# Early loads, a reordered fill, convolution edges from PSUM, and inverse transforms without transposes, in a fused attention-and-FFN kernel on one core

## The chip, the core and the metric

One core of a Trainium2 chip (trn2). The time is device microseconds of one execution of the whole kernel; the times of several executions are given as their median. The kernel uses TensorE (PE, with PEld for its weight loads), VectorE (DVE), ScalarE (ACT), GpSimd (POOL) and the queue of SyncE (SP), which issues all loads and stores.

## The reference

Eight sequences of 256 positions with 256 channels, all in float32; one layer of a long-convolution attention and one of a routed FFN, each followed by a layer norm. For one sequence:

```python
q, k, v = u @ Wq.T + bq, u @ Wk.T + bk, u @ Wv.T + bv
q, k = dwconv(q.T, convq_w, convq_b), dwconv(k.T, convk_w, convk_b)   # 3 taps, 2 zeros in front
kv = k * v.T
y = irfft(rfft(kv, 512) * rfft(ssm_kernel, 512))[..., :256]
y = (y + kv * D_skip[:, None]) * q
x = layernorm(u + y.T @ Wo.T + bo)
gate = sigmoid(x @ router_weight + router_bias)
out = layernorm(x + gate[:, None] * (gelu(x @ w1 + b1) @ w2 + b2))
```

The reference selects the top half of 512 positions for the FFN; with 256 positions all of them are selected.

## The kernel before, in words

**Numbers in two parts.** From sequence 2 on (and from the inverse transform of sequence 1 on) a float32 product is made of fp32r matmuls: each operand is split into a high part (fp32r) and a rest, and `product` (L292) sums hi·hi, lo·hi and hi·lo into one PSUM bank. ScalarE makes high parts, VectorE or GpSimd the rests. The first sequences use plain fp32 matmuls (the helpers whose names end in 32), because the weights are not split yet.

**One sequence** goes through: `project` of k, v, q (L333); the convolution (`first_tap` on ScalarE, L589; the two other taps, `shifted`, on VectorE, L752); `mend_edge` (L765), which subtracts from the first two columns the bias of the taps that reach into the padding; `make_kv`; `transpose_kv` and `forward`, a transform of 128 frequencies for each of the two blocks of 128 positions; `filter_products` and `filter_sums` (VectorE, with one addition on GpSimd, `add_products`), which give z in two parts n; the inverse transform (`inverse`, L408): tables as weights, z as the 256 moving columns, result Y in bank 2 with positions on the partitions; `keep_y` (ScalarE copies Y to SBUF, L621); `transpose_y` (TensorE, four 128x128 transposes into bank 3, L421); `gate_y` (times q, L833); `attention_out`; residual and norm; then `transpose_x1`, the hidden layer (`hidden`, L448, four groups g of two 128-row parts, each in its bank `HID[g]`), GELU, and the down projection (`ffn_down_hi` and, for the rests of h that GpSimd makes in `split_h`, `ffn_down_lo`, both into `FFN[t]`).

**Order.** All engines run hand-written lists, held together by semaphores. `body(i)` holds the FFN of sequence i, the inverse transform to norm of sequence i+1, and the projections to filter products of sequence i+2. Bodies 0 to 5 are full (`front`), body 6 has no sequence to start, body 7 only its FFN. Ahead of them each engine has a list for the fill: TensorE L556 to L578, ScalarE L714 to L747, VectorE L985 to L1023, GpSimd L1090 to L1115; SyncE's loads are at L237 to L283, after one increment for each of the 16 entries of `started`. TensorE's body 0 (L517 to L533) is the general one; the other engines have most of their part of it in their fill lists.

**Banks.** `HID[0]` and `FFN[0]` are both bank 7, so hidden group 0 waits for the residual of the sequence before (`r2_ready`, L465). `HID[3]` is bank 5, also the bank of the projected k. Y and `FFN[1]` share bank 2; YT, ATT and X1T share bank 3. The splits of weights into parts (`split_w1` and the like on ScalarE, `rest_...` on GpSimd, L1062 to L1073) all lie in the fill lists.

## Time and profile before

| | |
|---|---|
| three runs | 205.3, 209.11, 204.7 us; median 205.3 us |
| profiled execution | 203.87 us, of which 201.4 us span from first to last instruction |
| mean granted TensorE clock | 0.996 |
| HBM traffic | 8.21 MB read, 2.10 MB written, 51 GB/s over the span |

The profile is that of one execution. Its time is 2.47 us over its span and 1.4 us under the median of the runs. TensorE's matmuls overlap, so the duration of one is longer than the distance between two; that distance is read from the starts in the timeline. "fp32r" as a type stands only with outputs of the other engines; in TensorE's rows the operands' type prints as f32 throughout, and what is fp32r is told by the names (those ending in _hi and _lo).

### The profile page before, as it was taken

What the parts mean: (1) busy time and instruction counts of PE and PEld (TensorE: products, weight loads), DVE (VectorE), ACT (ScalarE), POOL (GpSimd) and SP (SyncE); (2) the same over time, 40 slices, a digit from 0 to 9 for tenths busy, and PEclk for the clock granted to TensorE, in tenths of its full rate; (3) what the DMA queues carried; (4) which work ended last, traced back from release to release, by engine and by line L of the source; (5) the groups of instructions that cost most, each with busy time, mean ns of one, the idle gap of its engine ahead of it and who ended that gap; (6) DMA issues with size and microseconds to landing.
All of it is one profiled execution on the core that took longest, in us unless ns stands there. A gap on an engine that the chain in (4) does not pass through costs nothing.

```text
span 201.4 us, 4217 instructions
## 1 busy us (share of the span) xinstructions
PE 184.9 (92%) x1444; PEld 178.3 (89%) x1444; DVE 167.5 (83%) x389; ACT 115.7 (57%) x261; POOL 111.4 (55%) x119
## 2 busy tenths in 40 slices
PE   5799888886999999999999999999999996999990
PEld 5587677785999999999999999999999986998990
DVE  0649989998799789997999799979999799557853
ACT  2467474667056973599257925795459734861800
POOL 1178939999381756367455737283718344741211
PEclk9999999999999999999999999999999999999998
DMA  3994012000110005000500023000300030010101
GB/s 122 288 419 177 0 32 77 0 5 0 54 50 3 0 7 156 0 3 0 146 14 2 2 68 92 0 3 1 104 5 0 2 107 0 0 52 3 54 0 52
DMA packets 7130, 10.56 MB, mean 52 GB/s; under 512 B 707, under 2 KB 5062, under 8 KB 6854
## 3 DMA queue, kind: packets, MB, share of 16 engines
q1 hardware_dynamic: 7110, 10.31, 15.5%
q8 instruction: 11, 0.18, 0.4%
q14 instruction: 9, 0.07, 0.1%
HBM read 8.21 MB, written 2.10 MB: 51 GB/s over the span
## 4 chain that ended last, share of the span: by engine, by line
PE 66%; DVE 12%; POOL 8%; issue 6%; DMA 2%; ACT 2%; SPq 1%; POOLq 0%; DVEq 0%; ACTq 0%
PE bank L300 15%; PE bank L304 8%; PE bank L453 7%; PE bank L454 6%; PE bank L457 6%; PE bank L502 5%; PE bank L503 5%; PE bank L511 5%; POOL w_lo L1064 3%; POOL h_lo L1051 2%; DMA ssm<-ssmT_in 2%; DVE acc L762 2%; PE bank L445 1%; PE bank L425 1%; DVE MG L811 1%
## 5 line engine op out<-in xcount | busy, mean ns | idle before, releaser
L1058 POOL TENSOR_TENSOR rstd<-var_eps,mhalf 128x2 f32<-128x2 f32 x15 | 11.0, 735 | 54.9 <-DVE var_eps L861 54.9
L1051 POOL TENSOR_TENSOR h_lo<-h_f,h_hi 128x512 fp32r<-128x512 f32 x28 | 36.5, 1317 | 5.3 <-ACT h_hi L656 5.3
L654 ACT ACTIVATE h_f<-bank,cols 128x256 f32<-128x256 f32 x64 | 30.6, 485 | 9.2 <-PE bank L457 9.0
L453 PE MATMUL bank<-x1T_hi,w_hi 128*128 128x256 f32 x128 | 33.1, 284 | 1.9 <-DVE r L896 1.7
L454 PE MATMUL bank<-x1T_hi,w_lo 128*128 128x256 f32 x128 | 32.9, 282 | 0.0
L502 PE MATMUL bank<-w_hi,h_hi 128*128 128x256 f32 x128 | 31.9, 287 | 0.0
L503 PE MATMUL bank<-w_lo,h_hi 128*128 128x256 f32 x128 | 31.3, 282 | 0.0
L762 DVE SCALAR_TENSOR_TENSOR acc<-bank,cols,acc 128x255 f32<-128x255 f32 (+1 forms) x64 | 26.5, 472 | 1.6 <-ACT acc L603 1.6
L656 ACT ACTIVATE h_hi<-bank,cols 128x256 fp32r<-128x256 f32 x56 | 27.6, 493 | 0.0
L453 PEld LDWEIGHTS bank<-x1T_hi,w_hi 128*128 128x128 f32 x128 | 24.1, 188 | 2.3 <-issue 1.8
L457 PE MATMUL bank<-x1T_lo,w_hi 128*128 128x256 f32 x128 | 24.3, 281 | 0.0
L502 PEld LDWEIGHTS bank<-w_hi,h_hi 128*128 128x128 f32 x128 | 24.1, 189 | 0.2 <-DVE h_hi L928 0.2
L503 PEld LDWEIGHTS bank<-w_lo,h_hi 128*128 128x128 f32 x128 | 24.2, 189 | 0.0
L454 PEld LDWEIGHTS bank<-x1T_hi,w_lo 128*128 128x128 f32 x128 | 24.1, 188 | 0.0
L603 ACT ACTIVATE acc<-bank,tap_bias,cols 128x256 f32<-128x256 f32 x32 | 16.7, 582 | 12.3 <-PE bank L304 6.4
L632 ACT ACTIVATE x<-r,shift,rstd 128x256 f32<-128x256 f32 x14 | 7.7, 595 | 26.1 <-POOL shift L1060 26.1
L511 PE MATMUL bank<-w_hi,h_lo 128*128 128x256 f32 x128 | 18.4, 284 | 1.7 <-POOL h_lo L1051 1.7
L300 PE MATMUL bank<-u_hi,wqkv_hi 128*128 128x256 f32 x72 | 19.4, 291 | 0.0
L457 PEld LDWEIGHTS bank<-x1T_lo,w_hi 128*128 128x128 f32 x128 | 19.1, 188 | 0.0
L300 PE MATMUL bank<-u_hi,wqkv_lo 128*128 128x256 f32 x72 | 18.6, 280 | 0.0
L511 PEld LDWEIGHTS bank<-w_hi,h_lo 128*128 128x128 f32 x128 | 16.5, 189 | 2.2 <-POOL h_lo L1051 2.2
L619 ACT ACTIVATE z_hi<-z 128x512 fp32r<-128x512 f32 x14 | 8.7, 634 | 13.6 <-DVE z L825 13.6
(125 smaller groups left out, 502.8 us busy)
## 6 DMA issues: line engine op xcount, KB each, us to landing
x_f<-u_in SPq DMA_DIRECT2D x8, 256.0 KB, 3.0
w_f<-w_in SPq DMA_DIRECT2D x2, 1024.0 KB, 7.9
u_f<-uT_in SPq DMA_DIRECT2D x7, 256.0 KB, 3.3
out<-r SPq DMA_DIRECT2D x7, 256.0 KB, 3.3
wqkv_f<-wqkvT_in SPq DMA_DIRECT2D x3, 256.0 KB, 4.5
tables<-tables_in SPq DMA_DIRECT2D x1, 320.0 KB, 4.8
ssm<-ssmT_in SPq DMA_DIRECT2D x1, 256.0 KB
h_f<-uT_in SPq DMA_DIRECT2D x1, 256.0 KB, 5.5
```

Of the source, the lines that this page charges most:

```text
L300: pe.matmul(out_ap, a, b, start=n == 0, stop=False)
L453: pe.matmul(HID[g][:, j, :], w1_hi[:, fs[k]], x1T_hi[:, k, :], start=k == 0, stop=False)
L454: pe.matmul(HID[g][:, j, :], w1_lo[:, fs[k]], x1T_hi[:, k, :], start=False, stop=False)
L457: last = pe.matmul(HID[g][:, j, :], w1_hi[:, fs[k]], x1T_lo[:, k, :], start=False, stop=k == KD - 1)
L502: pe.matmul(FFN[t][:, 0, :], h_hi[:, f, ts], w2_hi[:, fs], start=f == 0, stop=False)
L503: pe.matmul(FFN[t][:, 0, :], h_hi[:, f, ts], w2_lo[:, fs], start=False, stop=False)
L511: pe.matmul(FFN[t][:, 0, :], h_lo[:, f, ts], w2_hi[:, f * D:(f + 1) * D], start=False, stop=False)
L603: act.activation(acc[:, m, e, :], projected(s, 2 * m, e), ACT.Identity, bias=tap_bias[:, 1 - m, e, 2:3], scale=cols[:, wcol:wcol + 1]).the ...
L654: last = act.activation(h_f[:, g, j, :], HID[g][:, j, :], ACT.Gelu_apprx_tanh, bias=bias)
L656: last = act.activation(h_hi[:, f, :], HID[g][:, j, :], ACT.Gelu_apprx_tanh, bias=bias)
L762: dve.scalar_tensor_tensor(out=a, in0=projected(s, 2 * m, e)[:, 0:L - PAD + tap], scalar=cols[:, wcol:wcol + 1], in1=a, op0=ALU.mult, op1= ...
L1051: pool.tensor_tensor(h_lo[:, 2 * g:2 * g + 2, :], h_f[:, g, :, :], h_hi[:, 2 * g:2 * g + 2, :], ALU.subtract).then_inc(h_lo_done, 1)
```

## The change

- SyncE: the 16 increments of `started` go behind the first nine loads.
- TensorE's warm-up uses an own tile of zeros (eight matmuls for six), set by VectorE first of all.
- Edges: ScalarE's first tap leaves the first two columns out; VectorE writes these from PSUM with their own bias (`edge_columns`), two operations per convolution; `mend_edge` goes.
- Inverse transforms, of all sequences: the parts of z become the weights and the table the 128 moving columns, per block b and half of the channels e, with the result straight in bank 3 as YT. `keep_y` and `transpose_y` go, with their semaphores, the tile y and the wait in `ffn_down_hi`.
- The last two sequences take their hidden groups in other banks (`HID_LAST`).
- Fill: ScalarE and GpSimd split the weights in another order, VectorE interleaves the taps otherwise, GpSimd waits for z twice, and TensorE's projection of k of sequence 2 moves from body 0 ahead of `forward32(1)`; body 0 then projects v, transposes x1 and projects q.

The core of the diff (calls of `hidden` that only gain the argument s, renamings and the constants of the edges are left out):

```diff
         X = [bank[0], bank[1]]
-        Y = bank[2]
         YT = ATT = X1T = bank[3]
         KPS, QPS = bank[5], bank[6]
         VPS = KVT = bank[4]
         HID = [bank[7], bank[0], bank[1], bank[5]]
+        HID_LAST = [bank[5], bank[0], bank[1], bank[6]]
         FFN = [bank[7], bank[2]]
...
+        def hid(s, g):
+
+            return (HID if s < S - 2 else HID_LAST)[g]
...
         def _(sp):
-            for done, one in started:
-                sp.sem_inc(done, one)
             sp.dma_start(u_f[:, :, :], uT[0]).then_inc(ld_u, 16)
...
             sp.dma_start(u1_f, uT[1]).then_inc(ld_u1, 16)
+            for done, one in started:
+                sp.sem_inc(done, one)
...
             def keep_warm(bank, count):
 
                 for _ in range(count):
-                    pe.matmul(bank[:, 0, 0:P], sel_f[:, :], sel_f[:, :], start=True, stop=True)
+                    pe.matmul(bank[:, 0, 0:P], warm[:, :], warm[:, :], start=True, stop=True)
...
             def inverse32(s):
 
+                pe.wait_ge(filt_set, 1)
                 pe.wait_ge(z_ready, 2 * s + 2)
-                for b in range(NT):
-                    for n in range(2):
-                        last = pe.matmul(Y[:, b, :], tables[:, (2 + n) * P:(3 + n) * P], z[:, n, b, :], start=n == 0, stop=n == 1)
+                for e in range(KD):
+                    for b in range(NT):
+                        for n in range(2):
+                            last = pe.matmul(YT[:, e, b * P:(b + 1) * P], z[:, n, b, e * P:(e + 1) * P],
+                                             tables[:, (2 + n) * P:(3 + n) * P], start=n == 0, stop=n == 1)
                 last.then_inc(y_ready, 1)
...
-                after(pe, y_kept, s)
-                after(pe, r2_ready, 2 * s)
                 for b in range(NT):
-                    last = product(Y[:, b, :], [(*tab(2 + n), z_hi[:, n, b, :], z_lo[:, n, b, :]) for n in range(2)],
-                                   late=(z_lo_done, 2 * s + 2) if b == 0 else None)
+                    for e in range(KD):
+                        es = slice(e * P, (e + 1) * P)
+                        last = product(YT[:, e, b * P:(b + 1) * P],
+                                       [(z_hi[:, n, b, es], z_lo[:, n, b, es], *tab(2 + n)) for n in range(2)],
+                                       late=(z_lo_done, 2 * s + 2) if b == e == 0 else None, late_a=True)
                 last.then_inc(y_ready, 1)
-
-            def transpose_y(s):
-                pe.wait_ge(y_kept, s + 1)
-                for e in range(KD):
-                    for b in range(NT):
-                        last = pe.transpose(YT[:, e, b * P:(b + 1) * P], y[:, b, e * P:(e + 1) * P], ident)
-                last.then_inc(yT_ready, 1)
...
             def hidden_bank(s, g, mid, front):
                 if s == 0:
                     pe.wait_ge(w1_hi_done, g + 1)
                     pe.wait_ge(w1_lo_done, g + 1)
-                if g == 0:
+                if g == 0 and front:
                     pe.wait_ge(r2_ready, 2 * s + 1)
                 elif g == 3 and front:
                     pe.wait_ge(conv_step[0], 4 * (s + 2) + 4)
+                elif g == 3 and mid:
+                    pe.wait_ge(conv_step[1], 4 * S)
                 elif g in (1, 2) and mid:
                     pe.wait_ge(mul_done, 2 * (s + 1) + 2)
...
                 pe.wait_ge(r2_ready, 2 * s + t + 1)
-                if t == 1 and mid:
-                    pe.wait_ge(y_kept, s + 2)
                 ts = slice(t * P, (t + 1) * P)
...
             def body(i, mid=True, front=True, load=True, first=False):
-                if front:
+                if first:
+                    project(i + 2, which=(1,))
+                elif front:
                     project(i + 2, which=(0,))
                 transpose_x1(i)
-                if front:
+                if first:
+                    project(i + 2, which=(2,))
+                elif front:
                     project(i + 2, which=(1, 2))
...
                     ffn_up_first(i, mid, front)
                     inverse(i + 1)
                     ffn_up(i, mid, front, pairs=range(2, NG))
-                    transpose_y(i + 1)
                     transpose_kv(i + 2)
...
-            pe.wait_ge(ones_set, 2)
-            keep_warm(Y, 6)
+            pe.wait_ge(warm_set, 1)
+            keep_warm(bank[2], 8)
             for e in range(KD):
                 project32(0, 0, e)
             for e in range(KD):
                     project32(1, m, e)
             inverse32(0)
             project32(1, 2, 0)
-            transpose_y(0)
             project32(1, 2, 1)
             attention_out32(0)
             transpose_kv(1)
+            project(2, which=(0,))
             forward32(1)
-            schedule(pe, body)
...
-                    act.activation(acc[:, m, e, :], projected(s, 2 * m, e), ACT.Identity, bias=tap_bias[:, 1 - m, e, 2:3],
+                    act.activation(acc[:, m, e, PAD:], projected(s, 2 * m, e)[:, PAD:], ACT.Identity, bias=tap_bias[:, 1 - m, e, 2:3],
                                    scale=cols[:, wcol:wcol + 1]).then_inc(tapped, 1)
...
-            def keep_y(s):
-                act.wait_ge(y_ready, s + 1)
-                after(act, yT_ready, s)
-                act.activation(y[:, :, :], Y[:, :, :], ACT.Copy).then_inc(y_kept, 1)
...
                 gelu(i, 0, both=mid)
                 gelu(i, 1, both=mid)
-                if mid:
-                    keep_y(i + 1)
-                else:
+                if not mid:
                     norm2(i - 1)
...
             first_tap(0, 0)
             split_wqkv(0)
             split_wqkv(1)
+            split_wqkv(2)
+            split_weight(ld_tab, tab_hi[:, :], tables[:, 0:4 * P], tab_hi_done)
             act.wait_ge(filt_ready, 1)
...
             act.wait_ge(g1_set, 2)
             for n in range(2):
                 act.activation(H[:, 1, 1, n, :], H[:, 1, 0, 1 - n, :], ACT.Copy).then_inc(filt_set, 1)
-            split_wqkv(2)
-            split_weight(ld_tab, tab_hi[:, :], tables[:, 0:4 * P], tab_hi_done)
+            split_w1(0)
             first_tap(0, 1)
-            split_w1(0)
+            split_w1(1)
             first_tap(1, 0)
-            split_w1(1)
             split_u(2)
-            keep_y(0)
             split_w1(2)
             split_w1(3)
             split_weight(ld_wo, wo_hi[:, :], wo_f[:, :], wo_hi_done)
+            split_w2(0)
+            split_w2(1)
+            split_w2(2)
             first_tap(1, 1)
             split_weight(ld_b2, b2_hi[:, :], b2_f[:, :], b2_hi_done, loads=2)
             act.wait_ge(ones_set, 2)
             act.activation(sel[:, :], sel_f[:, :], ACT.Copy).then_inc(sel_set, 1)
+            split_w2(3)
             keep_kvT(1)
-            for g in range(NG):
-                split_w2(g)
             norm1(0)
             schedule(act, body, start=1)
...
+            def edge_columns(s, m, e):
+
+                dve.wait_ge(tapped, 4 * s + 2 * m + (e + 1 if s == m == 0 else KD))
+                wcol = (C_KW, C_QW)[m] + 2 * KD + e
+                dve.scalar_tensor_tensor(out=acc[:, m, e, 0:PAD], in0=projected(s, 2 * m, e)[:, 0:PAD],
+                                         scalar=cols[:, wcol:wcol + 1], in1=tap_bias[:, 1 - m, e, 0:PAD],
+                                         op0=ALU.mult, op1=ALU.add).then_inc(edged[m], 1)
+
             def shifted(s, m, taps=(1, 0)):
 
                 for tap in taps:
+                    if tap == 1 and not s == m == 0:
+                        for e in range(KD):
+                            edge_columns(s, m, e)
                     for e in range(KD):
                         if tap == 1:
-                            dve.wait_ge(tapped, 4 * s + 2 * m + (e + 1 if s == m == 0 else KD))
+                            if s == m == 0:
+                                edge_columns(s, m, e)
+                            dve.wait_ge(edged[m], KD * s + e + 1)
                         else:
                             dve.wait_ge(conv_step[m], 4 * s + e + 1)
...
-            def mend_edge(s, m):
-
-                dve.wait_ge(conv_step[m], 4 * s + 2)
-                a = acc[:, m, :, 0:PAD]
-                dve.tensor_tensor(a, a, edge[:, 1 - m, :, :], ALU.subtract).then_inc(edged[m], 1)
...
             def gate_y(s):
 
-                dve.wait_ge(yT_ready, s + 1)
+                dve.wait_ge(y_ready, s + 1)
                 dve.wait_ge(conv_step[1], 4 * s + 4)
-                dve.wait_ge(edged[1], s + 1)
...
+            dve.memset(warm[:, :], 0.0).then_inc(warm_set, 1)
...
             filter_products(0, 0)
             dve.wait_ge(filt_set, 2)
             filter_products(0, 1)
+            shifted(0, 1, taps=(1,))
             filter_sums(0, 0)
-            shifted(0, 1, taps=(1,))
             filter_sums(0, 1)
             shifted(0, 1, taps=(0,))
-            mend_edge(0, 1)
-            shifted(1, 0)
-            mend_edge(1, 0)
+            shifted(1, 0, taps=(1,))
             gate_y(0)
+            shifted(1, 0, taps=(0,))
             make_kv(1)
             shifted(1, 1)
-            mend_edge(1, 1)
             residual1(0)
             set_b2()
             filter_products(1, 0)
...
             pool.tensor_tensor(ssm[0:1, 0, :], ssm[0:1, 0, :], skip[:, :], ALU.add).then_inc(skip_set, 1)
             rest_wqkv(0)
             rest_wqkv(1)
+            rest_wqkv(2)
+            rest(tab_hi_done, tab_lo[:, :], tables[:, 0:4 * P], tab_hi[:, :], tab_lo_done)
             pool.wait_ge(ld_bo, 16)
             add_bo(0)
             add_products(0, 0)
             add_products(0, 1)
-            rest_wqkv(2)
-            rest(tab_hi_done, tab_lo[:, :], tables[:, 0:4 * P], tab_hi[:, :], tab_lo_done)
+            pool.wait_ge(z_ready, 2)
             rest_w1(0)
             rest_w1(1)
             split_u(2)
             rest_w1(2)
+            rest_w1(3)
+            rest(wo_hi_done, wo_lo[:, :], wo_f[:, :], wo_hi[:, :], wo_lo_done)
+            rest_w2(0)
+            rest_w2(1)
             deviation(0, 0, x1_ready, 0)
-            rest_w1(3)
+            rest_w2(2)
             add_products(1, 0)
             add_products(1, 1)
-            rest(wo_hi_done, wo_lo[:, :], wo_f[:, :], wo_hi[:, :], wo_lo_done)
-            for g in range(NG):
-                rest_w2(g)
+            pool.wait_ge(z_lo_done, 4)
+            rest_w2(3)
             add_bo(1)
```

## Rows read from the trace of the kernel before

**Rows 1.** The page's first part: busy us, share of the span, instructions

```profile
PE 184.9 (92%) x1444; PEld 178.3 (89%) x1444; DVE 167.5 (83%) x389; ACT 115.7 (57%) x261; POOL 111.4 (55%) x119
```

**Rows 2.** The page's fourth part: chain that ended last, by engine

```profile
PE 66%; DVE 12%; POOL 8%; issue 6%; DMA 2%; ACT 2%; SPq 1%; POOLq 0%; DVEq 0%; ACTq 0%
```

**Rows 3.** Windows, first and last of five: PE, PEld, DVE, ACT, POOL busy; clock; DMA

```profile
56.77:78.32 21.55, 21.55 (x184) 21.55 (x183) 19.46 (x46) 13.62 (x33) 11.91 (x14) 1.00 0.10 27
...
142.98:164.50 21.52, 21.52 (x184) 21.51 (x182) 19.72 (x48) 13.49 (x32) 10.84 (x13) 1.00 0.08 26
```

**Rows 4.** Timeline of PE in a full body: start, us, engine, line, operation

```profile
107.43 0.29 PE L300 MATMUL bank<-z_hi,tab_hi 128*128 128x256 f32 x1
...
108.88 0.28 PE L453 MATMUL bank<-x1T_hi,w_hi 128*128 128x256 f32 x1
...
111.72 0.60 PE L425 MATMUL bank<-tables,y 128*128 128x128 f32 x4
112.16 0.60 PE L395 MATMUL bank<-tables,kv 128*128 128x128 f32 x4
...
114.49 1.11 PE L511 MATMUL bank<-w_hi,h_lo 128*128 128x256 f32 x8
```

**Rows 5.** Timeline of all engines at the start of body 6

```profile
165.49 0.61 PE L310 MATMUL bank<-sel_f 128*128 128x128 f32 x4
...
165.69 0.60 ACT L644 ACTIVATE x1T_hi<-bank 128x512 fp32r<-128x512 f32 x1 [0.75 <-PE bank L445]
...
166.32 0.69 DVE L873 TENSOR_TENSOR x1T_lo<-bank,x1T_hi 128x512 fp32r<-128x512 f32 x1
...
167.78 0.36 PE L453 MATMUL bank<-x1T_hi,w_hi 128*128 128x256 f32 x1 [1.68 <-DVE r L896]
```

**Rows 6.** Timeline of PE's weight loads, two of a dense run

```profile
161.54 0.19 PEld L503 LDWEIGHTS bank<-w_lo,h_hi 128*128 128x128 f32 x1
161.66 0.19 PEld L502 LDWEIGHTS bank<-w_hi,h_hi 128*128 128x128 f32 x1
```

**Rows 7.** Groups by line and form: count, busy us, mean ns of one

```profile
L762 DVE SCALAR_TENSOR_TENSOR acc<-bank,cols,acc 128x254 f32<-128x254 f32 x32 | 13.8, 470 | 0.0
...
L769 DVE TENSOR_TENSOR acc<-acc,edge 128x4 f32<-128x4 f32 x16 | 8.0, 499 | 0.0
...
L300 PEld LDWEIGHTS bank<-z_hi,tab_hi 128*128 128x128 f32 x28 | 5.2, 187 | 0.0
...
L445 PEld LDWEIGHTS bank<-tables,x 128*128 128x128 f32 x32 | 3.6, 140 | 2.1 <-ACT x L632 1.7 <-DVE x L903 0.4
```

**Rows 8.** Timeline of POOL in a full body: last remainder of h

```profile
113.61 1.29 POOL L1051 TENSOR_TENSOR h_lo<-h_f,h_hi 128x512 fp32r<-128x512 f32 x1 [0.17 <-ACT h_hi L656]
```

**Rows 9.** Timeline of all engines at the start of the kernel

```profile
0.73 0.31 POOL L1090 MEMSET b_f<- 128x256 f32 x1 [0.29 <-POOLq L1166]
...
1.68 0.38 SPq L239 DMA_DIRECT2D u_f<-uT_in  x1
```

**Rows 10.** Timeline of PE in the fill and in body 0

```profile
24.98 1.96 PE L387 MATMUL bank<-wo_f,y 128*128 128x256 f32 x8
...
28.07 1.99 PE L369 MATMUL bank<-h_f,tables 128*128 128x256 f32 x8 [0.69 <-ACT h_f L609]
...
32.46 0.66 PE L445 MATMUL bank<-tables,x 128*128 128x128 f32 x4 [0.98 <-ACT x L632]
...
50.45 0.50 PE L511 MATMUL bank<-w_hi,h_lo 128*128 128x256 f32 x2 [1.17 <-POOL h_lo L1051]
```

**Rows 11.** Timeline of DVE in the fill: second z of sequence 0

```profile
19.65 0.98 DVE L825 TENSOR_TENSOR z<-MB 128x512 f32<-128x512 f32 x1
```

**Rows 12.** Timeline of POOL in the fill

```profile
30.06 0.95 POOL L1058 TENSOR_TENSOR rstd<-var_eps,mhalf 128x2 f32<-128x2 f32 x1 [3.38 <-DVE var_eps L861]
...
36.89 6.35 POOL L1064 TENSOR_TENSOR w_lo<-w_f,w_hi 128x512 fp32r<-128x512 f32 x4
...
44.58 5.82 POOL L1051 TENSOR_TENSOR h_lo<-h_f,h_hi 128x512 fp32r<-128x512 f32 x4
```

More of the change, by code:

```diff
@@ L79, in program @@
         sel_f = sb("sel_f", [P, P])
+        warm = sb("warm", [P, P])
         sel = sb("sel", [P, P], f32r)
         ssm = sb("ssm", [P, NT, D])
-        edge = sb("edge", [P, 2, KD, PAD])
-        tap_sum = sb("tap_sum", [P, 2, KD])
+        edge = sb("edge", [P, 3, 2, KD])
         tap_bias = sb("tap_bias", [P, 2, KD, 3])
@@ L152, in program @@
         b2_hi_done, b2_lo_done, b2_set = sem("b2_hi_done"), sem("b2_lo_done"), sem("b2_set")
-        sel_set = sem("sel_set")
+        sel_set, warm_set = sem("sel_set"), sem("warm_set")
         cols_set = sem("cols_set")
@@ L446, in transpose_x1, with hidden @@
                 last.then_inc(x1T_ready, 1)
-            def hidden(g, j, hi=True, lo=True):
+            def hidden(s, g, j, hi=True, lo=True):
                 fs = [slice(k * DFF + (2 * g + j) * P, k * DFF + (2 * g + j + 1) * P) for k in range(KD)]
@@ L452, in hidden @@
                     for k in range(KD):
-                        pe.matmul(HID[g][:, j, :], w1_hi[:, fs[k]], x1T_hi[:, k, :], start=k == 0, stop=False)
-                        pe.matmul(HID[g][:, j, :], w1_lo[:, fs[k]], x1T_hi[:, k, :], start=False, stop=False)
+                        pe.matmul(hid(s, g)[:, j, :], w1_hi[:, fs[k]], x1T_hi[:, k, :], start=k == 0, stop=False)
+                        pe.matmul(hid(s, g)[:, j, :], w1_lo[:, fs[k]], x1T_hi[:, k, :], start=False, stop=False)
                 if lo:
                     for k in range(KD):
-                        last = pe.matmul(HID[g][:, j, :], w1_hi[:, fs[k]], x1T_lo[:, k, :], start=False, stop=k == KD - 1)
+                        last = pe.matmul(hid(s, g)[:, j, :], w1_hi[:, fs[k]], x1T_lo[:, k, :], start=False, stop=k == KD - 1)
                     return last
@@ L475, in ffn_up_first @@
                     hidden_bank(s, g, mid, front)
-                    hidden(g, 0, lo=False)
+                    hidden(s, g, 0, lo=False)
                 pe.wait_ge(x1T_lo_done, s + 1)
                 for g in range(2):
-                    hidden(g, 0, hi=False)
-                    hidden(g, 1).then_inc(hid_ready, 1)
+                    hidden(s, g, 0, hi=False)
+                    hidden(s, g, 1).then_inc(hid_ready, 1)
             def ffn_up(s, mid, front, pairs):
@@ L484, in ffn_up @@
                     hidden_bank(s, g, mid, front)
-                    hidden(g, 0)
-                    hidden(g, 1).then_inc(hid_ready, 1)
+                    hidden(s, g, 0)
+                    hidden(s, g, 1).then_inc(hid_ready, 1)
             def ffn_down_hi(s, t, mid, pairs=range(NG)):
@@ L576, in _ @@
             transpose_kv(1)
+            project(2, which=(0,))
             forward32(1)
-            schedule(pe, body)
+            schedule(pe, body, start=1)
         @block.scalar
@@ L777, in set_edges @@
                 dve.wait_ge(ld_cols, 16)
-                dve.tensor_tensor(tap_sum[:, :, :], tap[0], tap[1], ALU.add).then_inc(edge_step, 1)
-                dve.tensor_tensor(tap_bias[:, :, :, 0], tap[2], bias, ALU.mult).then_inc(edge_step, 1)
-                dve.tensor_tensor(edge[:, :, :, 1], tap[0], bias, ALU.mult)
-                dve.wait_ge(edge_step, 1)
-                dve.tensor_tensor(edge[:, :, :, 0], tap_sum[:, :, :], bias, ALU.mult).then_inc(edge_step, 1)
-                dve.wait_ge(edge_step, 2)
-                dve.tensor_tensor(tap_bias[:, :, :, 1], tap_bias[:, :, :, 0], after_conv, ALU.add).then_inc(edge_step, 1)
+                for n in (2, 1, 0):
+                    dve.tensor_tensor(edge[:, n, :, :], tap[n], bias, ALU.mult).then_inc(edge_step, 1)
+                dve.wait_ge(edge_step, 3)
+                dve.tensor_tensor(tap_bias[:, :, :, 0], edge[:, 2, :, :], after_conv, ALU.add).then_inc(edge_step, 1)
                 dve.wait_ge(edge_step, 4)
-                dve.tensor_tensor(tap_bias[:, :, :, 2], tap_bias[:, :, :, 1], edge[:, :, :, 0], ALU.add).then_inc(edges_set, 1)
+                dve.tensor_tensor(tap_bias[:, :, :, 1], tap_bias[:, :, :, 0], edge[:, 1, :, :], ALU.add).then_inc(edge_step, 1)
+                dve.wait_ge(edge_step, 5)
+                dve.tensor_tensor(tap_bias[:, :, :, 2], tap_bias[:, :, :, 1], edge[:, 0, :, :], ALU.add).then_inc(edges_set, 1)
             def make_kv(s):
```

13 lines of the change are left out of this document (3 added, 10 removed).

## Prediction

> **What bounds the kernel now.** I read the shares of busy time first: TensorE is busy 92% of the span, VectorE 83%, ScalarE and GpSimd about half [rows 1]. The chain that ended last agrees: 66% of it is TensorE [rows 2]. An average hides stages, so I then cut the span at the first projection matmul of each body. From 56.77 to 164.50 us five bodies take about 21.55 us each; TensorE is busy for all of it at a granted clock of 1.00, VectorE for some 19.7 [rows 3] (the first and the last of the five stand there). There is no wait to remove in that stretch: what is added to TensorE's work, or taken from it, comes five times over. Before it lies the fill, after it the tail, and there TensorE waits; the steps below name the waits.
>
> **Price of the new inverse.** In a full body the old inverse runs from 107.43 to 108.88 (12 matmuls, 1.45 us), and the four transposes of y from 111.72 to 112.16 (0.44): 1.89 us [rows 4]. The new one is two blocks by two halves of the channels by two parts by three terms: 24 matmuls, each with its own weight load, but 128 columns instead of 256. The trace has no fp32r matmul of 128 columns, so one is bounded:
> - below, by half of the present spacing of 0.12 us (1.45 over 12): 0.06, if columns alone count. Total 1.45, a gain of 0.44 per sequence.
> - above, by an fp32 matmul of 128 columns: it is two instructions, and the four of the two warm-up matmuls last 0.61 us together [rows 5] where a matmul by itself lasts 0.28 [rows 4], so they start 0.11 apart and one matmul costs 0.22. Total 5.28, a loss of 3.39.
> - between them lies the weight load. The fp32r loads start 0.12 apart, one after the other [rows 6], and one lasts 187 ns where the load for a transpose lasts 140 [rows 7]. The loads are as closely packed as the matmuls, and the change leaves their size alone. If they set the pace, a matmul of 128 columns costs what one of 256 does.
>
> The nearest row is the fp32r load itself, the same instruction in the same sequence: 0.119, so 24 x 0.119 = 2.86, a loss of 0.97 per sequence. The fp32 loads of the warm-up keep up with 0.11; then 2.64 and a loss of 0.75. I keep 0.11 to 0.119 as the likeliest case.
>
> The Trainium skill ("TensorE: Matmul & The Clock Gate", Back-to-back issue gap) gives about 81 ns per load-and-matmul pair at 128 columns in a stream; as an estimate, 24 x 0.081 = 1.94, about what the old pair of steps cost. Its section "LDWEIGHTS" puts a load of 128 columns at 128/1.2 = 107 ns whatever the contraction, and so speaks for the pace of the loads. No row here decides between the two.
>
> **Cover that goes.** The transposes of y also gave GpSimd time. Its last remainder of h ends at 113.61 + 1.29 = 114.90 [rows 8]; TensorE takes it six matmuls into the run that starts at 114.49, at 115.20 [rows 4]. The margin is 0.30, and 0.44 of it goes: a new wait of some 0.15 per full body, with the rest of the down projection queued behind it. ScalarE's copy of y also goes, but the GELU behind it waits for TensorE anyway. The loss per full body is 0.97 + 0.15 = 1.12, times five 5.6 us (0.9 and 4.5 at a spacing of 0.11).
>
> **Edges.** Each mending subtraction (16 of them, mean 0.50 us) gives way to two scalar_tensor_tensor of two columns. The nearest row is the same operation at 254 columns, 0.47 [rows 7]; below, they could cost nothing beside the tap behind them. So per body two mends (1.0) become between 0 and 1.9, and VectorE is busy for 20.7 at most of a body of 22.7. TensorE covers that: 0. Uncovered it would be 0.9 per body.
>
> **Fill.** Sixteen semaphore increments stand on SyncE's queue ahead of the first load, which is issued at 1.68; GpSimd starts at 0.73 [rows 9]. Moved behind nine loads, they let these loads start 0.95 earlier, and x, w1 and w2 keep their places behind the increments. The warm-up no longer waits for GpSimd's and VectorE's memsets and ends about as the first data land: 0. The fp32 inverse itself is as long as before (16 instructions of 0.11 for 8 of about 0.22), but ahead of the gate a copy of some 0.6 (as the one of x1T in [rows 5]) and 0.44 of transposes go. With the 0.95 that is 2.0: the fp32 output projection starts near 23 instead of 24.98. The key projection of sequence 2 then fills the 0.69 in which TensorE waits for the copied kv before 28.07 [rows 10].
> The next limit is the normalised x of sequence 0. The second z, at 19.65 + 0.98 = 20.6 before [rows 11], comes near 19.2 (0.95, and one tap of 0.47 that now precedes both sums while GpSimd adds). GpSimd then has eight splits of 1.25 to 1.6 (6.35 for four [rows 12]) ahead of its deviation, which came at 30.06 after 3.38 idle [rows 12]: at 1.25 it is reached at 29.2. Deviation and normalisation take 2.2, as they did (30.06 to 32.46), so the transposes come near 31.4 instead of 32.46 [rows 10], with TensorE idle for some 1.9 before them. From there I see no wait. The four w2 remainders that ran from 36.89 to 43.24 pushed those of h to 44.58 to 50.40 [rows 12], for which TensorE waited until 50.45 [rows 10]; now three are done by 31.5 and the last by 37.4, and those of h end near 45.2, when TensorE wants them. Adding up from 31.4: transposes and query projection 2.0; hidden 2.86, inverse 2.86, hidden 2.86; kv transposes 0.5; 74 matmuls of down projection, output and forward transform 8.8: the second body starts at 51.3 instead of 56.77. Gain 5.4, with the longer inverse of sequence 1 paid. Bounds: 0.95 (the early loads alone) and 7 (the 1.9 before the transposes gone too).
>
> **Tail.** In body 6 TensorE stands for 1.68 until 167.78, for the residual that frees bank 7; its x is ready from ScalarE at 165.69 + 0.60 = 166.29 [rows 5]. On bank 5 it starts then: 1.45 gained. The longer inverse gives back 1.4, and the transposes of y with the switch behind them save 0.5. Gain 0.6.
>
> **Sum.** -5.4 + 5.6 - 0.6 = -0.4 us at 0.119; -5.6 + 4.5 - 0.8 = -1.9 at 0.11; the middle is -1.2. The profiled execution took 203.87 us (span 201.4, 2.5 around it); the median of the three runs shown is 205.3, 1.4 above it. From the median the forecast is 204.1 us: five full bodies pay back what fill and tail gain.
>
> **Rivals.**
> 1. *Four-pass price.* Below 256 columns fp32r costs what fp32 does, 0.22. For it: no row has fp32r below 256 columns, and the fp32 row is the only matmul with that shape. Against: an fp32r matmul is one instruction of 0.12 at 256 columns, an fp32 one two of 0.22. Five bodies lose 5 x 3.5 = 17.7, the fill gains 3, the tail loses 1.8: +16.5, 222 us. The point from which the kernel is slower by over 2% is a price of about 0.16.
> 2. *Columns count.* The loads are not the limit, and a matmul costs 0.06 to 0.09. For it: loads and matmuls are equally full, so the trace can't say which paces. Against: the fp32r load is 47 ns longer than a transpose's. Full bodies between a gain of 1.5 and a loss of 2.1, the fill gains 6 to 7, the tail 1.3: 196 to 200 us.
> 3. *The fill doesn't give.* GpSimd's queue, which now holds eight splits ahead of the first deviation, is itself late, and only the early loads count: a gain of 1 to 2 with the loss of 5.6, so 208 to 210 us. For it: GpSimd is what bound the fill. Against: its 3.38 idle before 30.06 is room for nearly three splits [rows 12].
>
> **How the numbers follow.** Likeliest case 0.65, four-pass 0.17, columns 0.12, no fill 0.06. The forecast is the likeliest; by itself it spans 201 to 207. The range, 197.5 to 209.5, takes in most of the columns case and of the no-fill case, and leaves out the four-pass case and a little below, nearly 2 in 10. About 2% (4.1 us) is what a measurement can tell from no change. Faster: 0.11 of the columns case and 0.08 of the likeliest, 0.19. Slower: 0.17, 0.03 of no fill, 0.02 of the likeliest, 0.22. Within: 0.59.
>
> **What would show it.** Right: the inverse's matmuls 0.11 to 0.12 apart; bodies of 22.3 to 22.7 us with TensorE busy throughout but for a short wait at the remainders of h; the second body starting near 51; no wait for the residual in body 6. Wrong: matmuls 0.06 or 0.22 apart; the second body starting after 54; bodies longer than the inverse explains, which would point to VectorE or to the remainders.

## The result, and the profile after

The changed kernel takes 203.7 us (median of five runs, 203.5 to 203.83); the kernel before took 204.93 (five runs, the three above among them, 204.7 to 209.11). The ratio is 0.9937 [0.9922, 0.9953]: 0.6% faster, well inside the 2% that count as no change. The forecast was 204.1. A second set of runs, `e_changed_again` below, gives 0.9932 [0.9893, 0.997]; in the runs beside the other experiments the kernel before came down to 203.0 now and then, so the gain is smaller than the spread of its times. Ratios leave out runs that a disturbance of the chip made longer; the medians named beside them do not.

The profiled execution took 203.57 us, its span 201.7 (before: 203.87 and 201.4). So by the traces the span grew by 0.3, where the sum had it shrink by 1.2; what lies around the span is 1.9 instead of 2.5. The rest of the 1.2 between the medians is that the profiled execution of before (203.87) lies below all five runs of it (lowest 204.7). The match with the forecast is therefore in part luck, and the terms are what to look at.

The full bodies, cut at the first projection matmul as in [rows 3] (window, its length, then busy time and count of PE, PEld, DVE, ACT, POOL, the granted clock, DMA share, GB/s):

```profile
51.87:74.50 22.63, 22.63 (x192) 22.48 (x191) 20.02 (x49) 13.49 (x32) 12.25 (x14) 1.00 0.07 24
...
142.42:165.06 22.64, 22.64 (x192) 22.41 (x190) 20.05 (x49) 13.02 (x31) 10.86 (x13) 1.00 0.09 27
```

The second body starts at 51.87 instead of 56.77, each full body takes 22.64 instead of 21.55, and what follows 165.06 takes 36.64 instead of 36.90: -4.90 + 5 x 1.09 - 0.26 = +0.3.

Where the 1.09 sits shows on TensorE in the body that starts at 97.14 (start, duration, engine, line, operation, count, idle time before):

```profile
104.70 0.22 PE L303 MATMUL bank<-tab_hi,z_hi 128*128 128x128 f32 x1
104.76 0.28 PE L303 MATMUL bank<-tab_lo,z_hi 128*128 128x128 f32 x1
...
107.33 0.34 PE L452 MATMUL bank<-x1T_hi,w_hi 128*128 128x256 f32 x1
107.50 0.28 PE L453 MATMUL bank<-x1T_hi,w_lo 128*128 128x256 f32 x1
...
112.10 0.38 PE L501 MATMUL bank<-w_hi,h_hi 128*128 128x256 f32 x1
112.31 0.28 PE L502 MATMUL bank<-w_lo,h_hi 128*128 128x256 f32 x1
...
112.67 1.29 PE L510 MATMUL bank<-w_hi,h_lo 128*128 128x256 f32 x8
113.80 0.28 PE L512 MATMUL bank<-b_hi,sel 128*128 128x256 f32 x1
```

The 24 matmuls take 107.33 - 104.70 = 2.63, or 0.110 each; 1.45 + 0.44 of before are gone [rows 4]. Three small stalls stand beside them, to be read from the distance between starts where 0.12 is usual: 0.05 when the columns go back to 256 (107.33 to 107.50), 0.09 at the last GELU (112.10 to 112.31), 0.17 in the run of eight (1.13 instead of 0.96). 2.63 - 1.89 + 0.05 + 0.09 + 0.17 = 1.05 of the 1.09. None of these stalls has an idle mark, and the body counts as 100% busy: a busy TensorE is not a full one. The second stands where the last part of GELU ends at 112.04 (111.53 + 0.51 on ScalarE's timeline) and its first matmul starts at 112.10; before, that part was there 0.48 early (113.54 for 114.02). The last is GpSimd's (here the last remainder of h ends at 113.41, 0.74 after the run has begun):

```profile
112.12 1.29 POOL L1046 TENSOR_TENSOR h_lo<-h_f,h_hi 128x512 fp32r<-128x512 f32 x1 [0.17 <-ACT h_hi L652]
```

The groups that answer to [rows 7] (shape, count, busy us, mean ns, idle before):

```profile
L303 PEld LDWEIGHTS bank<-tab_hi,z_hi 128*128 128x128 f32 x56 | 10.7, 191 | 0.0
...
L751 DVE SCALAR_TENSOR_TENSOR acc<-bank,cols,tap_bias 128x2 f32<-128x2 f32 x32 | 5.5, 212 | 1.8 <-ACT acc L604 1.7
```

The new loads last as long as all other fp32r loads. The durations of the 32 edge operations add up to 5.5 us, where those of 16 mends added up to 8.0. By the windows VectorE is not busy for less, though: 20.04 of a full body, where it was 19.77 at most.

In the fill, TensorE has two marked waits between 18 and 37 us (timeline of TensorE), and GpSimd comes to the deviation through its eight splits with 0.18 idle instead of 3.38 [rows 12] (timeline of GpSimd, second block):

```profile
19.21 2.02 PE L382 MATMUL bank<-tables,z 128*128 128x128 f32 x16 [0.32 <-DVE z L825]
31.66 0.66 PE L444 MATMUL bank<-tables,x 128*128 128x128 f32 x4 [1.97 <-ACT x L628]
```
```profile
26.59 2.50 POOL L1059 TENSOR_TENSOR w_lo<-w_f,w_hi 128x512 fp32r<-128x512 f32 x2
29.27 0.95 POOL L1053 TENSOR_TENSOR rstd<-var_eps,mhalf 128x2 f32<-128x2 f32 x1 [0.18 <-DVE var_eps L860]
```

In body 6 the wait for the residual [rows 5] has gone, and there is one for x instead:

```profile
165.86 0.66 PE L444 MATMUL bank<-tables,x 128*128 128x128 f32 x4 [0.66 <-ACT x L628]
166.35 0.61 PE L313 MATMUL bank<-warm 128*128 128x128 f32 x4
167.20 0.39 PE L452 MATMUL bank<-x1T_hi,w_hi 128*128 128x256 f32 x1 [0.24 <-ACT x1T_hi L640]
```

### The profile page after: what moved, and what is told of

It reads as the page before. It is cut to its first block, busy times and chain, and to the rows that moved or that the text cites. A ratio compares the mean times of both kernels' runs of the same rounds, so it can differ in the third digit from the quotient of the medians.

```text
span 201.7 us, 4333 instructions
## 1 busy us (share of the span) xinstructions
PE 191.9 (95%) x1508; PEld 186.2 (92%) x1508; DVE 164.8 (82%) x406; ACT 111.4 (55%) x253; POOL 109.0 (54%) x119
## 4 chain that ended last, share of the span: by engine, by line
PE 76%; DVE 9%; issue 5%; ACT 4%; POOL 3%; POOLq 0%; DVEq 0%; ACTq 0%
PE bank L303 18%; PE bank L307 9%; PE bank L452 7%; PE bank L456 7%; PE bank L453 7%; PE bank L501 6%; PE bank L502 6%; PE bank L510 6%; PE bank L329 2%; PE bank L313 2%; PE bank L444 2%; DVE acc L770 1%; PE bank L400 1%; POOL rstd L1053 1%; DVE z L825 1%
## 5 line engine op out<-in xcount | busy, mean ns | idle before, releaser
L501 PE MATMUL bank<-w_hi,h_hi 128*128 128x256 f32 x128 | 32.6, 292 | 0.0
L604 ACT ACTIVATE acc<-bank,tap_bias,cols 128x254 f32<-128x254 f32 x32 | 16.7, 582 | 10.2 <-PE bank L329 5.6
L846 DVE TENSOR_TENSOR y_lo<-y,y_hi 128x512 fp32r<-128x512 f32 x7 | 9.5, 1363 | 14.1 <-ACT y_hi L625 14.1
L510 PE MATMUL bank<-w_hi,h_lo 128*128 128x256 f32 x128 | 19.0, 287 | 0.0
```

The costliest lines, as they stand in the source:

```text
L501: pe.matmul(FFN[t][:, 0, :], h_hi[:, f, ts], w2_hi[:, fs], start=f == 0, stop=False)
L510: pe.matmul(FFN[t][:, 0, :], h_lo[:, f, ts], w2_hi[:, f * D:(f + 1) * D], start=False, stop=False)
```

## Experiments

My theory: each weight load paces its matmul at 128 columns, so the new inverse costs about 1 us per full body; the reordered fill and the banks of the tail pay that back; the edges cost nothing. Rivals: columns or a floor of the instruction set the price; the edge operations lengthen the body; the fill gains only through the new inverse's shorter chain; only the early loads count.

**What paces the new inverse.** Three kernels are the changed one with one size of its inverse altered. The first weighs 64 columns of z (half of the channels of y are left out), the second sweeps 64 table columns (half of y's positions are left out), the third sweeps 256.

```diff
 e_weights64
-es = slice(e * P, (e + 1) * P);  YT[:, e, b * P:(b + 1) * P]
+es = slice(e * P, e * P + 64);   YT[0:64, e, b * P:(b + 1) * P]
 e_cols64
-YT[:, e, b * P:(b + 1) * P] ... *tab(2 + n)
+YT[:, e, b * P:b * P + 64] ... tab(2 + n)[0][:, 0:64], tab(2 + n)[1][:, 0:64]
 e_cols256
+YT[:, e, :] ... tab_hi[:, 2 * P:4 * P], tab_lo[:, 2 * P:4 * P]
```

> The changed kernel with only 64 of the 128 columns of z in each weight load of the inverse from sequence 1 on, over all 128 table columns: half of the channels are left out of y. Theory, the weight load sets the pace: a load of half the columns is 135 to 140 ns long instead of 191, and the matmuls are 0.055 to 0.075 us apart, bounded by the load or by 128 columns at one cycle (0.053); the inverse takes 1.4 to 1.8 us and the body 21.5 to 21.8. Rival A, two array cycles per column: 0.107 to 0.11 apart as before, the body 22.6 us. Rival B, a floor per matmul of 0.11 whatever its operands: 0.11 too.

> The changed kernel with only the first 64 of the 128 table columns in each matmul of the inverse from sequence 1 on: half of y is left out, weights and their loads as they are. Theory, the weight load sets the pace: the inverse's matmuls stay 0.110 us apart, the body stays within 0.1 of 22.64 us. Rival A, an fp32r matmul below 256 columns takes two array cycles per column: 0.055 to 0.065 apart, the inverse 1.4 instead of 2.63 and the body near 21.5 us. Rival B, one cycle per column and a floor per matmul: 0.110 too, which the kernel with narrower weights tells apart.

> The new inverse keeps its 24 matmuls and weight loads, but each sweeps 256 columns instead of 128 (the two parts of the output blocks are computed alike, so y is wrong; nothing else changes). Theory: the load paces the 128-column matmul at 0.110, and 256 columns cost 0.119 or 0.12 as elsewhere in the body: the inverse takes 2.86 to 2.9, bodies 22.85 to 22.9, time 204.9 us. Rival: columns cost what they cost below 128 as well (twice the columns, twice the price): 0.22 each, the inverse 5.3, bodies 25.3, 217 us.

A full body (windows) of `e_weights64`, of `e_cols64` and of `e_cols256`, in this order; then, of `e_weights64`, the first matmuls of an inverse and what follows it (timeline of TensorE), and the group of its loads:

```profile
94.64:116.10 21.46, 21.46 (x193) 21.27 (x191) 20.06 (x49) 13.46 (x32) 12.51 (x14) 1.00 0.12 38
```
```profile
98.96:121.61 22.65, 22.65 (x192) 22.49 (x191) 20.04 (x49) 13.47 (x32) 12.28 (x14) 1.00 0.12 35
```
```profile
75.19:97.99 22.80, 22.80 (x192) 22.63 (x191) 20.05 (x49) 13.49 (x32) 12.32 (x14) 1.00 0.12 35
```
```profile
102.22 0.22 PE L303 MATMUL bank<-tab_hi,z_hi 128*64 128x128 f32 x1
102.28 0.22 PE L303 MATMUL bank<-tab_lo,z_hi 128*64 128x128 f32 x1
...
103.66 0.33 PE L452 MATMUL bank<-x1T_hi,w_hi 128*128 128x256 f32 x1
```
```profile
L303 PEld LDWEIGHTS bank<-tab_hi,z_hi 128*64 128x64 f32 x56 | 7.3, 135 | 0.0
```

Half the moving columns change nothing (22.65), twice as many add 0.16 (0.119 each), half the weight columns take the run from 2.63 to 1.44, 0.060 each, and the body to 21.46. With weights of 128 columns the load sets the price, whether 64 or 128 columns are swept; neither columns nor a floor of the instruction does. Whether the 0.060 is the price of the shorter load or of the 128 columns that it sweeps, these three don't separate. Each of them ran once: 196.94, 205.36 and 205.06 us (in `e_cols64` the fill is longer, its second body starts at 53.66). Shorter loads alone, with as many instructions, take back all that the five bodies had lost.

The Trainium skill ("TensorE: Matmul & The Clock Gate", LDWEIGHTS) has a load cost its columns over 1.2, so 107 ns for 128 and 53 for 64, whatever the contraction: the starts 0.110 and 0.060 us apart agree, and so does the difference between the loads, 135 ns instead of 191, though each of them lasts longer than the rule has it. Its figure of 81 ns per pair at 128 columns (Back-to-back issue gap) differs from the 110 of this stream of fp32r pairs; the measurement decides.

**The inverse alone, and all but the inverse.** `e_old_inverse` is the changed kernel with the old inverse, copy and transposes from sequence 1 on; `e_inverse_only` is the kernel before with the new inverse, from sequence 1 on too.

```diff
 e_old_inverse
-last = product(YT[:, e, b * P:(b + 1) * P], [(z_hi[..., es], z_lo[..., es], *tab(2 + n)) ...])
+last = product(Y[:, b, :], [(*tab(2 + n), z_hi[:, n, b, :], z_lo[:, n, b, :]) ...])
+transpose_y(i + 1)        keep_y(i + 1)
 e_inverse_only: the opposite, in the kernel before
```

> The changed kernel with the inverse of before (table as weights, 256 columns, copy of y, transposes) from sequence 1 on; sequence 0, edges, fill and banks stay changed. Theory: the new inverse costs 1.09 us in each of five full bodies, about 0.8 in body 0 and 0.5 to 1 in the tail, and nothing else in the change costs anything. Then the bodies are 21.55 us again, the second body starts near 51 and the time is 196.5 to 197.5 us. Rival A, the edges cost part of the 1.09: bodies of 21.7 to 22.2 us, 198 to 200 us. Rival B, the fill gained only because the chain of y was shorter: the second body starts after 53, 199 us or more.

> The kernel before with nothing but the new inverse, from sequence 1 on. Theory: five full bodies of 22.6 us, 5.4 us more; in body 0 the wait for GpSimd's remainders hides the longer inverse; the tail loses 0.5 to 1: 204.9 + 6 to 6.5 = 211 us. Rival A, part of the 1.09 us per body is the edges': bodies of 21.9 to 22.4, 207 to 209.5 us. Rival B, the transposes and the copy of y were on the path of the fill too: body 0 gets shorter by 0.5 to 1 and the time is 210 us.

`e_old_inverse`: 197.91 us (197.61 to 198.2), ratio 0.9652 [0.9527, 0.9778]; `e_inverse_only`: ratio 1.0259 [1.0045, 1.0472], its lowest run 209.62. A full body (windows) of `e_old_inverse`, then of `e_inverse_only`:

```profile
94.95:116.50 21.55, 21.55 (x184) 21.55 (x183) 20.06 (x49) 13.96 (x33) 12.42 (x14) 1.00 0.14 39
```
```profile
82.73:105.35 22.62, 22.62 (x193) 22.46 (x192) 19.65 (x47) 13.47 (x32) 12.28 (x14) 1.00 0.11 35
```

The inverse carries the whole length of the body in both directions. The time of `e_inverse_only` is not the inverse's alone: in its profiled execution (214.28 us) the granted clock is 0.83 from 40 to 45 us and 0.50 from 45 to 50, behind a wait of 1.64 for z_lo. Without the new inverse, the second body still starts at 51.90, so the fill does not need it. That run was 0.4 us above what I expected, since the shorter inverse meets GpSimd's remainders too early there (timeline of TensorE):

```profile
45.60 0.50 PE L520 MATMUL bank<-w_hi,h_lo 128*128 128x256 f32 x2 [1.00 <-POOL h_lo L1068]
```

**Lost cover.** `e_cover` moves four matmuls of the second down projection ahead of the remainders' part of the first.

```diff
 ffn_down_hi(i, 0, mid)
+ffn_down_hi(i, 1, mid, pairs=range(0, 1))
 ffn_down_lo(i, 0)
...
-ffn_down_hi(i, 1, mid)
+ffn_down_hi(i, 1, mid, pairs=range(1, NG))
```

> The changed kernel with the first four matmuls of the second down projection (0.48 us) moved ahead of the remainders' part of the first, in full bodies. Theory: of the 1.09 us a body, about 0.25 is TensorE standing at the last remainders of h, since the y transposes no longer cover them; bodies of 22.4, 1.0 to 1.3 us less in all: 202.5 us. Rival A: the output projection then starts later by what the four matmuls take and x of the next sequence is late by it: bodies of 22.6 or more, 203.7 us. Rival B: there is no such wait, the 1.09 is all in the inverse: bodies of 22.64.

Bodies of 22.51 (74.83 to 97.34), 0.13 shorter, half of what I expected; 203.52 us (203.47 to 203.93), ratio 0.9881 [0.9822, 0.994], where `e_changed_again` on the same chip took 204.31 (0.9932). The eight matmuls now take 1.11 like undisturbed ones, the bump at the last GELU stays (timeline of TensorE):

```profile
89.85 0.38 PE L501 MATMUL bank<-w_hi,h_hi 128*128 128x256 f32 x1
90.06 0.29 PE L502 MATMUL bank<-w_lo,h_hi 128*128 128x256 f32 x1
...
90.90 1.11 PE L510 MATMUL bank<-w_hi,h_lo 128*128 128x256 f32 x8
```

So the transposes of y had covered two waits, ScalarE's and GpSimd's, and this edit hides one.

**The fill.** `e_late_loads` puts the semaphore increments back ahead of SyncE's first load; `e_pool_order` gives GpSimd the old order of its fill; `e_changed_again` is the changed kernel, unaltered, on the same chip.

```diff
 e_late_loads
+for done, one in started: sp.sem_inc(done, one)
 sp.dma_start(u_f[:, :, :], uT[0])
...
-for done, one in started: sp.sem_inc(done, one)
 e_pool_order
-rest_wqkv(2); rest(tab...)                      # ahead of the additions for z
+rest_wqkv(2); rest(tab...)                      # behind them
-pool.wait_ge(z_ready, 2)                        # ahead of rest_w1(0)
-pool.wait_ge(z_lo_done, 4)                      # ahead of rest_w2(3)
-rest_w2(0); rest_w2(1); deviation(0, 0, ...); rest_w2(2); add_products(1, 0); add_products(1, 1); ...; rest_w2(3)
+deviation(0, 0, ...); rest_w1(3); add_products(1, 0); add_products(1, 1); rest(wo...); rest_w2(0) to rest_w2(3)
```

> The changed kernel with the sixteen increments ahead of the first load again. Theory: the head of the fill is a chain from the first loads to z of sequence 0, on which GpSimd's splits wait, so all that follows comes 0.95 us later: second body from 52.8, 204.6 us. Rival: past the head the fill hangs on the loads of w1 and w2 and on GpSimd's backlog, which do not move: second body from 51.9 to 52.2, 203.7 to 204 us.

> The changed kernel with GpSimd's fill list in the order of before: remainders of wqkv 2 and the tables behind the additions for z, those of wo and w2 behind the additions of sequence 1, no waits for z. Theory: this order is most of the fill's gain, because the w2 remainders again push those of h: second body from 55 to 56.5, 207 to 208.5 us. Rival: the gain came from the early loads and the shorter chain of y, and the order of GpSimd is worth under 1.5: second body before 53.4, under 205.2 us.

> The changed kernel itself, on the same chip as the three after it, for the comparison: 203.4 to 204 us, bodies of 22.64 us, the second body from 51.9.

`e_late_loads`: second body at 52.81, 0.94 later, as long as its first load (1.68 instead of 0.74); 204.53 us against 204.31 for `e_changed_again`, whose profiled execution lost 0.7 in another way (last section). Medians alone would hide the 0.94; the traces show it, and so do the runs with a granted clock of 0.999: 204.27 to 204.81, against 203.75 and 203.84. The start of the second body of `e_late_loads` (timeline of TensorE), against 51.87:

```profile
52.81 0.29 PE L303 MATMUL bank<-u_hi,wqkv_hi 128*128 128x256 f32 x1
```

`e_pool_order`: 211.32 us, ratio 1.0247 [1.0181, 1.0312], second body at 59.74, later than in the kernel before and 3 us later than my upper end. With GpSimd's old order nothing is left of the fill's gain, and its price here is not waits alone. The two longest waits on TensorE's timeline, and three stretches around and after them (windows):

```profile
20.51 3.02 PE L382 MATMUL bank<-tables,z 128*128 128x128 f32 x16 [2.30 <-DVE z L825]
41.86 0.69 PE L307 MATMUL bank<-tab_hi,z_lo 128*128 128x128 f32 x2 [2.02 <-DVE z_lo L831]
```
```profile
20.00:25.00 5.00, 4.49 (x21) 4.23 (x22) 3.62 (x11) 1.29 (x3) 5.00 (x4) 0.66 0.00 0
40.00:45.00 5.00, 3.14 (x15) 3.14 (x15) 5.00 (x11) 2.04 (x6) 5.00 (x5) 0.68 0.02 5
45.00:50.00 5.00, 5.00 (x30) 5.00 (x30) 1.68 (x5) 1.04 (x3) 3.38 (x3) 0.64 0.00 0
```

In these stretches the granted clock is 0.66, 0.68 and 0.64, a mix of its two levels of 1.2 and 2.4 GHz, and in the last one TensorE issues 30 matmuls in 5 us where it issues 43 in the same stretch of the changed kernel.

Both waits are for VectorE, and the traces show why it was late: its z and z_lo last longer where GpSimd splits beside them. Here are the first z of sequence 0 and the two z_lo of sequence 1 in `e_pool_order`, then in the kernel before with the wait that followed, then in the changed kernel (timelines of VectorE and TensorE):

```profile
17.10 1.58 DVE L825 TENSOR_TENSOR z<-MA 128x512 f32<-128x512 f32 x1
38.38 3.42 DVE L831 TENSOR_TENSOR z_lo<-z,z_hi 128x512 fp32r<-128x512 f32 x2
```
```profile
17.56 1.38 DVE L825 TENSOR_TENSOR z<-MA 128x512 f32<-128x512 f32 x1
37.40 3.45 DVE L831 TENSOR_TENSOR z_lo<-z,z_hi 128x512 fp32r<-128x512 f32 x2
40.90 0.50 PE L304 MATMUL bank<-z_lo,tab_hi 128*128 128x256 f32 x2 [1.60 <-DVE z_lo L831]
```
```profile
17.78 0.68 DVE L825 TENSOR_TENSOR z<-MA 128x512 f32<-128x512 f32 x1
35.75 1.29 DVE L831 TENSOR_TENSOR z_lo<-z,z_hi 128x512 fp32r<-128x512 f32 x2 [0.17 <-ACT z_hi L620]
```

In the first two kernels GpSimd is at work during them (its four remainders of w2 run from 37.88 and from 36.89) and is slower too, 1.57 and 1.59 a remainder instead of 1.25. The two z_lo last 2.1 us longer there than in the changed kernel, which is the size of the waits. In the changed kernel it stands still then, from 17.58 to 19.14 and from 34.43 to 37.13: the change's two new waits for z keep it so. What the two engines get in each other's way over, the runs don't show. Nor is the fill taken apart further: the own tile of the warm-up, ScalarE's order, VectorE's and the moved projection of k were not tried by themselves.

**The edges.** `e_edges` puts the old mending subtraction back into the changed kernel.

```diff
-edge_columns(s, m, e)           # acc's first two columns from PSUM, ahead of the taps
-acc[:, m, e, PAD:]              # ScalarE's first tap
+acc[:, m, e, :]
+mend_edge(s, m)                 # acc[:, m, :, 0:PAD] - edge, after them
```

> The changed kernel with the edges mended by the old subtraction of two columns after the taps, instead of two PSUM columns written ahead of them. Theory: VectorE's work on the edges is hidden by TensorE, as the change's own was: bodies 22.6 (22.55 to 22.7), second body 51.9 to 52.4 (each mend of the fill is some 0.2 us longer than a pair of edge operations), time 203.7 to 204.2 us. Rival: the edge columns are what lets VectorE keep up: bodies of 22.8 or longer, 205 us or more.

From 52.80 to 143.36 four bodies take 22.64 on average; one of them (windows):

```profile
98.06:120.74 22.68, 22.68 (x192) 22.54 (x191) 19.68 (x47) 13.50 (x32) 12.30 (x14) 1.00 0.11 37
```

The ratio to the kernel before is 0.9952 [0.9902, 1.0002], which holds the changed kernel's 0.9937 (ten runs, 203.54 to 211.89, median 210.54). VectorE is busy for 19.68 here and for 20.04 in the changed kernel, and the bodies are as long: TensorE covers the edges there, and the rival is out. In the tail they are not quite free. At the start of body 6 TensorE waits 0.47 for x here, and 0.47 too in `e_old_inverse`, which has the new edges (timelines of TensorE, in this order), against 0.66 in the changed kernel and 0.30 before:

```profile
166.65 0.66 PE L445 MATMUL bank<-tables,x 128*128 128x128 f32 x4 [0.47 <-ACT x L629]
```
```profile
160.24 0.66 PE L452 MATMUL bank<-tables,x 128*128 128x128 f32 x4 [0.47 <-ACT x L645]
```

So the edges and the new inverse each make this x about 0.19 later. The edge operations of the last query stand ahead of the residual in VectorE's list; how the inverse does it was not followed up.

**The banks of the tail.** `e_old_banks` undoes HID_LAST.

```diff
-return (HID if s < S - 2 else HID_LAST)[g]
+return HID[g]
```

> The changed kernel with the old banks for the hidden layer of the last two sequences. Theory: in body 6 the first hidden matmul again waits for the residual of sequence 5 that frees bank 7 (168.04 + 0.88 on VectorE), so it starts at 168.95 instead of 167.20 and the rest of the tail moves with it: span longer by 1.7, time 205.4 us; the bodies stay at 22.6. The banks then do give some 1.7 in the tail, and what took back most of it is the longer inverse of sequence 7 (1.3) and the later x of sequence 6 (0.3). Rival: the tail is bound by VectorE's z of sequence 7 and the residuals behind it, and the wait is hidden there: span longer by 0.3 or less, 203.7 to 204.0 us.

The start of body 6 (timeline of TensorE):

```profile
169.43 0.55 PE L452 MATMUL bank<-x1T_hi,w_hi 128*128 128x256 f32 x1 [1.70 <-DVE r L893]
```

The wait for the residual is back, and the time is 205.97 us (205.28 to 207.41), ratio 1.0082 [1.0037, 1.0128]. Its three runs with a mean granted clock of 0.996 took 205.28 to 205.29, 1.6 above the changed kernel's 203.7 and 1.3 to 1.5 above the three fastest of `e_changed_again` on the same chip (203.75 to 203.96). The banks are worth 1.3 to 1.6, where I expected 1.7; VectorE does not hide it. In the profiled execution (207.09) the wait costs more than itself: from 165 to 170 us the granted clock is 0.92, from 170 to 175 it is 0.74.

**A better version.** `e_best` is `e_old_inverse` with GpSimd's addition of bo to the x of sequence 1 moved behind the remainders of h.

```diff
 rest_w2(3)
-add_bo(1)
...
 split_h(i)
+if first: add_bo(1)
```

> The changed kernel with the old inverse, copy and transposes, and one addition on GpSimd (bo onto the x of sequence 1, 1.43 us) moved from ahead of the first remainders of h to behind them. Theory: with the short inverse the first down projection waits 1.00 us for these remainders, which end at 45.55 after the addition; 1.43 earlier they are there when TensorE comes, and the residual that reads the sum (47.75) still finds it. Second body at 50.9 instead of 51.90, bodies 21.5, time 196.9 us. Rival A: the remainders are then bound by the last GELU or by the split of z and give less than 0.4: 197.5 or more. Rival B: the addition is late for the residual behind it and the fill gets longer: second body at 52.3 or later, 198.3.

196.99 us (196.78 to 197.3), ratio 0.9613 [0.9568, 0.9659]; the 1.00 is gone (timeline of TensorE):

```profile
44.41 1.11 PE L520 MATMUL bank<-w_hi,h_lo 128*128 128x256 f32 x8
```

Of the kernels that leave nothing out it is the fastest: the change without its new inverse, and one addition moved.

## What held of the prediction, and what did not, step by step

- **Price of the inverse**: right in mechanism, and at the lower end of what I kept: 0.110, not 0.119. Terms of 2.64 and 2.86 against 2.63.
- **Cover**: mis-sized. I counted 0.15 for the last remainder of h; the three stalls together are 0.31, 0.17 of it the remainder, 0.09 a GELU for which I had seen a wait on ScalarE but none on TensorE, 0.05 the switch of columns. Price and cover missed in opposite ways, so 1.09 stands beside a forecast of 1.12 at the higher price, and of 0.9 at the lower one. Over five bodies the middle was short by 0.4.
- **Edges**: 0 in the bodies, as forecast, with VectorE at 20.04 where I allowed 20.7; an operation of two columns takes 212 ns, where the nearest row had 470. In the tail, where I counted nothing for them, they cost 0.19.
- **Fill**: the path was right (output projection at 22.80 for "near 23", the transposes of x at 31.66 for 31.4 after 1.97 idle for 1.9), the size 4.9 for 5.4. The start of the second body missed by 0.57; 0.26 of it is there at 31.66. Two stalls follow of the kind that I said I did not see: z_lo in the inverse of sequence 1 (0.2) and the last remainder of h (0.17, a run of eight that takes 1.13). Two numbers held for another reason than mine. The second z of sequence 0 was done at 19.07 for "near 19.2"; but the taps that I let bring 0.47 ran ahead of it before as well, and what got shorter is z itself: 0.68 + 0.69 instead of 1.38 + 0.98, since GpSimd stood still. And I added up the inverse of sequence 1 without the 1.60 that TensorE had stood there for z_lo, and gave no reason; that wait went because GpSimd now waits for z_lo as well.
- **Tail**: 0.26 for 0.6 to 0.8. The residual's wait went, as `e_old_banks` shows. But the transposes of x end and the warm-up starts 1.29 after the body does (166.35), where it was 0.99 (165.49 [rows 5], from 164.50): 0.3 is given back by an x that I had counted as standing still, about half of it by the edges and half by the new inverse. The other terms hang together more than my sum allows: in `e_old_inverse` what follows the full bodies (from about 159.6) takes 36.3, so beside the old inverse banks and edges give 0.6, and the new inverse costs the tail 0.3 where I had 0.9.
- **Sum**: -1.2 forecast, +0.3 in the spans. The terms on fill (0.6), bodies (0.4) and tail (0.4) all missed to the same side, against the change. The forecast for the median held by luck: the profiled execution of before was low for its kernel.
- **Rivals**: the four-pass price and the columns' price are out by the three sizes. "The fill doesn't give" is out by the trace of after; `e_pool_order` shows that the gain is gone with GpSimd's old order, though by VectorE and the clock and not by a late deviation alone.

## What to carry to other kernels

Swapping which operand is the weight did not make this product cheaper, because the number of weight loads doubled: 24 loads with 128 columns each took 2.63 us where 12 with 256 took 1.45. Count loads, not columns alone. When a step is removed from a full engine, look for what it covered on all others, ScalarE too; the stalls that follow here have no idle mark and show only in the distance between starts. Order a helper engine's spare work with an eye to what runs beside it: two waits on GpSimd made VectorE faster. And split a bundle: without the new inverse the span falls from 201.4 to 195.9, and that one part gives 5.8 back, more than all of it.

## What the runs showed of the hardware

- A 64-column weight load lasts 135 ns and a pair of it with 128 columns starts every 0.060 us; 128-column loads last 191 ns with starts 0.110 apart, whether 64 or 128 columns are swept, and 0.119 at 256.
- VectorE's additions and subtractions of 128x512 between SBUF tiles (z, z_lo) lasted 0.68 to 0.69 us in the fill of the changed kernel while GpSimd stood still, and up to 1.78 beside GpSimd's work in the kernel before and in `e_pool_order`; GpSimd's splits went from 1.25 to 1.57 or 1.59.
- One and the same wait in the fill had a second price in some executions. In the changed kernel's first profile the clock stays at 1.00 after TensorE's 1.97 for the x of sequence 0; in `e_changed_again` (TensorE's wait, then windows), after 1.93, it is granted 0.76 and then 0.89 of its full 2.4 GHz, and the second body starts at 52.56 instead of 51.87:

```profile
31.18 0.66 PE L444 MATMUL bank<-tables,x 128*128 128x128 f32 x4 [1.93 <-ACT x L628]
```
```profile
30.00:35.00 5.00, 3.81 (x24) 3.82 (x25) 5.00 (x9) 2.95 (x6) 3.75 (x4) 0.76 0.00 0
35.00:40.00 5.00, 5.00 (x42) 5.00 (x41) 4.80 (x14) 3.79 (x10) 3.36 (x4) 0.89 0.02 5
```

What decides between the two was not tried.
